# One filter pair and one unit's row bases computed on VectorE; evacuations, transfers and front steps reordered

## The chip, the cores and the metric

The kernel runs on all 8 cores of one Trainium2 chip, one image to each core and the whole filter to all. The metric is the device time of the slowest core in microseconds (us). Before the change it is 219.34 us (median of 3 runs, 219.26 to 219.35).

## The reference, cut to what matters

```python
# x: (8, 256, 80, 80) f32, W0: (256, 256, 3, 3), lora_A: (8, 256*9), lora_B: (256, 8)
def _gn(v, G=32, eps=1e-5):              # mean and variance over groups of 8 channels
    ...
def _L0_conv_ref(x, W0, lora_A, lora_B):
    base_out = conv3x3(x, W0)            # stride 1, padding 1
    low = conv3x3(x, lora_A.reshape(8, 256, 3, 3))
    delta = einsum('or,brhw->bohw', lora_B, low)
    return base_out + 2.0 * delta
x = x + _L0_conv_ref(_gn(x), W0, lora_A, lora_B)
```

## The kernel before

Each core normalizes its image by groups, convolves it with the filter into which the low-rank part has been merged, and adds the image. Channels are two halves `c` of 128 partitions; the 80 rows are two halves of 40, each ten tiles of four rows. A transform along the rows (six points for a tile of four output rows) replaces the three vertical taps: for every point there is a transformed filter of 3 x 256 columns and a transformed row for each tile. Two points with one "base" make a unit: `UNITS` are six of them, the ends (points 0 and 5) of image half 1 and of half 0, then pair A (points 1, 2) of both halves, then pair B (points 3, 4) of both. Products are in two parts of 16 bits: operands are rounded to f16 (`hi`) and what is left over is rounded again (`lo`), and hi*hi, hi*lo and lo*hi are summed. A unit has four products (two points by two halves of the output channels); a product is 36 matmuls of 400 columns in two of the eight PSUM banks. Unit n+1's product takes the banks of unit n's product of the same place, so TensorE waits for ScalarE to evacuate that one.

Every engine's list is written out by hand, and an instruction that waits holds up all that stands behind it on its engine.

TensorE: idle-time warm products, the low-rank products (line 1085), sums for the norms (1071, 1090), and all products of the convolution on line 1103. The first two units go by channel half (`FRONT`), since channel half 1 is normalized later; units 2 to 5 follow one after the other.

VectorE: statistics (707), merging of the low-rank part into the filter (`merge`, 698), bases (`start_transform`, 857), transformed rows (`end_transform`, 875, 882, 885), left-over parts of rows and filters (`round_lo`, 896, `lo_w`, 833), and the final sums of products into the image (`add_pair`, 911 to 926, `add_plane`, 958, `add_half_pair`, and lines 1046 and 1056 straight from PSUM).

ScalarE: its share of the statistics (`take_stats`, 463 and 468), centring (493), `hi` rounding of rows (`round_hi`, 541, `round_first_hi`, 549) and filters (`round_w`, 503), and all evacuations (`save_part`, 560, `copy_rest`, 576, `evacuate`, 586 and 588).

GpSimd issues accumulating transfers within the memory on the chip (`accum_op=ALU.add`): four that add the saved part of unit 1's products (`add_rest`, 432), the pairs' transformed filters (`add_even`, 421, and two in `add_odd`, 427), and, from unit 3 on, the bases (`add_far`, 438): ScalarE scales one row into `common` (`scale_near`, 526), and the transfer adds the other row. A filter pair needs a scaled copy by ScalarE (513), one transfer, two scaled copies (519) and two transfers. Pair A's is made at the start of the second channel half's work, pair B's during unit 3, through the buffer `spare`, which `copy_rest` uses before that.

SyncE's queue loads the low-rank operands, the image's first channel half in five transfers, the filter, and the other channel half, in this order, once GpSimd has written zeros that the low-rank operand needs.

ScalarE's list around unit 3 is, in this order: the copies of `copy_rest` with `scale_near` for unit 3 between them, `round_hi(3)`, `scale_near(4)`, `scale_even(1)`, two evacuations of unit 2, `scale_odd(1)` (which waits for a transfer), the third evacuation, four `round_w` of pair B (which wait for two transfers), the fourth evacuation, `scale_near(5)`, `round_hi(4)`, and, once VectorE has summed unit 2's products (`y_done`, because unit 3's evacuations reuse their slots), the four evacuations of unit 3.

Of the kernel before, what the change touches and what calls it, by code (L numbers as in the profile page):

```python
# [16 lines left out]
ALU = mybir.AluOpType  # L17
# [11 lines left out]
TAPS = 3  # L29
# [41 lines left out]
DMA_BASES = 3  # L71
# [54 lines left out]
def build(nc, x, w0t, lora_t, out):  # L126
# [3 lines left out]
    with ExitStack() as ctx:  # L130
# [115 lines left out]
        g_added = [[sem(f"g_added{m}{k}") for k in range(2)] for m in range(2)]  # L246
# [86 lines left out]
        def _(sp):  # L333
# [5 lines left out]
            def load_x(c):  # L339


                for n, (half, slot_row, r0, r1) in enumerate(((0, 1, 0, 20), (0, 21, 20, 40), (1, 1, 40, 60),
                                                              (1, 21, 60, 70), (1, 31, 70, 80))):
                    sp.dma_start(xs[:, half, c, slot_row:slot_row + r1 - r0, :].rearrange("p h w -> p (h w)"),
                                 x_v[c, :, r0 * W:r1 * W]).then_inc(x_loaded[c][n], 16)

            sp.wait_ge(zeros_ready, 1)
# [5 lines left out]
            load_x(0)  # L353
# [26 lines left out]
        def _(pool):  # L380
# [38 lines left out]
            def add_even(m):  # L419
                pool.wait_ge(even_scaled, m + 1)  # L420
                nc.gpsimd.dma_start(even, g_rows(0), accum_op=ALU.add).then_inc(even_added, 16)

            def add_odd(m):
                pool.wait_ge(even_added, 16 * (m + 1))
                for k, j in enumerate((PAIR_A, PAIR_B)[m]):
                    pool.wait_ge(odd_scaled, 2 * m + k + 1)
                    nc.gpsimd.dma_start(point_filter(j), even, accum_op=ALU.add).then_inc(g_added[m][k], 16)
# [24 lines left out]
            add_far(5, 0)  # L452
            add_far(5, 1)

        @block.scalar
        def _(act):
# [38 lines left out]
            def round_w(n):  # L495
# [3 lines left out]
                else:  # L499

                    m, k = divmod((n - FOLDED) // NC, 2)
                    act.wait_ge(g_added[m][k], 16)
                nc.scalar.activation(w_part(w_hi, n), g_tile(n), ACT.Identity, scale=w_scale[:]).then_inc(whi_ready, 1)  # L503

            def scale_even(m):

                if m:

                    for n in (2, 3):
                        act.wait_ge(rest_added[n], 16)  # L510
                    act.wait_ge(wlo_ready, FOLDED)
                act.wait_ge(merged, NC * MERGES)
                nc.scalar.activation(even, g_rows(2), ACT.Identity, scale=(A2, B2)[m]).then_inc(even_scaled, 1)

            def scale_odd(m):

                act.wait_ge(even_added, 16 * (m + 1))
                for j, scalar in zip((PAIR_A, PAIR_B)[m], ((PA, -PA), (PB, -PB))[m]):
# [26 lines left out]
            def round_first_hi(s, c):  # L545

                for k, (rows_there, count) in enumerate(((t_first, c + 1), (t_ready, done(s, c, 0)))):
                    act.wait_ge(rows_there, count)
                    nc.scalar.activation(u[:, s % 2, c, 0, tiles_of(0), k, :], t_rows[:, c, tiles_of(0), k, :],
                                         ACT.Identity, scale=row_scale[:, c:c + 1]).then_inc((hi_first, hi_ready)[k], 1)  # L550
# [11 lines left out]
            def copy_rest(n):  # L562
# [4 lines left out]
                if n < 2:  # L567

                    for k_there in range(2):
                        act.wait_ge(g_added[0][k_there], 16)  # L570
# [34 lines left out]
            round_first_hi(1, 0)  # L605
# [602 lines left out]
```

## Time and profile before

| What | Value |
|---|---|
| time, median of 3 runs | 219.34 us |
| profiled execution, its own time | 219.61 us |
| span of the slowest core (core 5) | 217.8 us |
| spans of the eight cores | 214.9 to 217.8 us |
| busy: TensorE matmul, VectorE, ScalarE, GpSimd | 181.2, 146.6, 102.6, 25.5 us |
| mean granted TensorE clock, core 5 | 0.937 |

The span runs from a core's first instruction to its last; the profiled execution's own time is 1.8 us longer than it. Busy time is the sum of the instructions of an engine, and a matmul that is streamed at a lower clock is busy for longer. The granted clock is the share of TensorE's full speed (2.4 GHz) that the chip gave in a stretch; 0.5 is its other level, 1.2 GHz.

### The profile page before, as it was taken

To read this page: it belongs to the slowest core of one execution; us is meant where nothing else is said; L and a number is where in the kernel's file an instruction comes from. 1 tells how busy PE (TensorE), PEld (TensorE's weight loads), DVE (VectorE), ACT (ScalarE), POOL (GpSimd) and SP (SyncE) were. 2 spreads that over 40 slices of the span, in tenths; PEclk is the share of its full clock that TensorE was granted. 3 is DMA by queue.
4 is the path that set the end of the run, shared out by engine and by line. 5 is a ranking of instruction groups with operands and counts; after the bars stand their busy time and mean duration, and the time that the engine had idled before them with its cause. 6 is when DMAs were issued, how large, how long until landed. Compare 5 with 4: busy or idle time off the path is not lost.

```text
span 217.8 us, 2376 instructions; the slowest of 8 cores (214.9 to 217.8 us)
## 1 busy us (share of the span) xinstructions
PE 181.2 (83%) x932; PEld 99.1 (45%) x932; DVE 146.6 (67%) x195; ACT 102.6 (47%) x107; POOL 25.5 (12%) x59
## 2 busy tenths in 40 slices
PE   6973889979999999999859929395049999999990
PEld 4422245535555555555425515142024555555570
DVE  2036979997859996032803301539999999999984
ACT  2756979598776897311850063690066111100000
POOL 4000002002004014600260040060000000000000
PEclk9999999999999999999988988859556999999999
DMA  3999991000806827997099839249600000077337
GB/s 76 254 285 327 329 345 54 0 2 0 144 3 124 165 41 138 163 171 94 0 134 156 155 53 192 45 64 161 79 2 0 0 3 0 0 301 301 144 160 301
DMA packets 12923, 27.04 MB, mean 124 GB/s; under 512 B 600, under 2 KB 8288, under 8 KB 12512
## 3 DMA queue, kind: packets, MB, share of 16 engines
q0 software_dynamic: 9984, 11.27, 34.2%
q1 hardware_dynamic: 2928, 15.62, 20.8%
q8 instruction: 7, 0.11, 0.2%
q14 instruction: 4, 0.03, 0.1%
HBM read 9.07 MB, written 6.55 MB: 72 GB/s over the span
## 4 chain that ended last, share of the span: by engine, by line
PE 30%; DMA 25%; DVE 20%; ACT 11%; issue 7%; POOL 3%; SPq 2%; DVEq 0%; ACTq 0%; POOLq 0%
PE ps L1103 28%; DMA spare<-w_full 7%; DMA common<-xs 6%; DMA xs<-x_dram 6%; DMA w_full<-spare 4%; DVE common L857 3%; ACT common L526 3%; DVE u L896 2%; DVE xs L926 2%; DMA prod<-spare 2%; POOL common L438 2%; DVE t_rows L875 2%; ACT u L541 2%; DVE xs L1056 2%; ACT prod L560 2%
## 5 line engine op out<-in xcount | busy, mean ns | idle before, releaser
L1103 PE MATMUL ps<-u,w_hi 128*128 128x395 f16 (+3 forms) x588 | 112.7, 351 | 24.0 <-ACT prod L588 22.2
L1103 PEld LDWEIGHTS ps<-u,w_hi 128*128 128x128 f16 x588 | 59.6, 103 | 73.6 <-ACT prod L588 24.2
L1103 PE MATMUL ps<-u,w_lo 128*128 128x395 f16 (+3 forms) x294 | 53.6, 329 | 0.0
L1103 PEld LDWEIGHTS ps<-u,w_lo 128*128 128x128 f16 x294 | 28.6, 98 | 20.2
L541 ACT ACTIVATE u<-t_rows,row_scale 128x1600 f16<-128x1600 f32 (+1 forms) x13 | 18.4, 1420 | 19.7 <-DVE t_rows L885 15.5
L896 DVE SCALAR_TENSOR_TENSOR u<-t_rows,row_scale,u 128x1600 f16<-128x1600 f32 (+1 forms) x15 | 23.0, 1546 | 5.2 <-ACT u L541 4.2
L882 DVE SCALAR_TENSOR_TENSOR t_rows<-common 128x800 f32<-128x800 f32 x8 | 7.9, 989 | 27.2 <-DMA common<-xs 27.2
L1085 PE MATMUL ps<-prod 16*128 16x512 f32 (+1 forms) x20 | 16.4, 995 | 1.5 <-DVE w_full L698 0.9
L588 ACT ACTIVATE prod<-ps,bias,evac_scale 128x800 f32<-128x800 f32 x12 | 11.4, 1010 | 13.0 <-DVE xs L926 13.0
L833 DVE SCALAR_TENSOR_TENSOR w_lo<-w_full,w_scale,w_hi 128x768 f16<-128x768 f32 x8 | 7.8, 1014 | 13.8 <-ACT w_hi L503 13.8
L707 DVE BATCH_NORM_STATS2 stats<-xs 128x6 f32<-128x400 f32 x16 | 8.2, 566 | 11.1 <-DMA xs<-x_dram 11.1
L438 POOL DMA_DIRECT2D common<-xs x6 | 10.2, 1784 | 30.0 <-ACT common L526 29.8
L857 DVE SCALAR_TENSOR_TENSOR common<-xs 128x400 f32<-128x400 f32 (+2 forms) x11 | 11.7, 1063 | 2.6 <-ACT xs L493 2.6
L493 ACT ACTIVATE xs<-xs,neg_mean 128x1600 f32<-128x1600 f32 (+4 forms) x7 | 10.8, 1542 | 2.0 <-DVE neg_mean L746 1.8
L586 ACT ACTIVATE prod<-ps,evac_scale 128x800 f32<-128x800 f32 x4 | 3.7, 928 | 16.9 <-PE ps L1103 16.9
L926 DVE SCALAR_TENSOR_TENSOR xs<-prod,xs 128x800 f32<-128x800 f32 x12 | 11.2, 986 | 0.0
L958 DVE TENSOR_TENSOR xs<-prod,xs 128x1600 f32<-128x1600 f32 x6 | 10.8, 1822 | 0.1
L503 ACT ACTIVATE w_hi<-w_full,w_scale 128x768 f16<-128x768 f32 x8 | 7.0, 926 | 8.0 <-DMA w_full<-spare 7.2
L1085 PEld LDWEIGHTS ps<-prod 16*128 16x128 f32 (+1 forms) x20 | 6.1, 324 | 10.0 <-issue 5.7
L1056 DVE SCALAR_TENSOR_TENSOR xs<-ps,evac_scale,xs 128x400 f32<-128x400 f32 (+2 forms) x20 | 9.4, 541 | 0.8 <-PE ps L1103 0.8
L519 ACT ACTIVATE w_full<-w_full 128x1536 f32<-128x1536 f32 x2 | 2.9, 1475 | 13.6 <-DMA spare<-w_full 13.6
L526 ACT ACTIVATE common<-xs 128x1600 f32<-128x1600 f32 x6 | 8.9, 1522 | 0.0
(101 smaller groups left out, 135.6 us busy)
## 6 DMA issues: line engine op xcount, KB each, us to landing
xs<-x_dram SPq DMA_DIRECT2D x6, 800.0 KB, 15.1
common<-xs POOLq DMA_DIRECT2D x6, 800.0 KB, 10.4
out_dram<-xs SPq DMA_DIRECT2D x3, 1600.0 KB, 5.3
xs<-x_dram SPq DMA_DIRECT2D x4, 400.0 KB, 16.9
prod<-spare POOLq DMA_DIRECT2D x4, 400.0 KB, 4.8
w_full<-w0t_dram SPq DMA_DIRECT2D x2, 768.0 KB, 15.8
spare<-w_full POOLq DMA_DIRECT2D x2, 768.0 KB, 10.8
prod<-spare POOLq DMA_DIRECT2D x2, 768.0 KB, 8.0
```

The source lines that it names most:

```text
L438: nc.gpsimd.dma_start(both_points(common[:, c]), two_rows(half, c, BASE_ROWS[pair][1], tiles_of(None)), accum_op=ALU.add).then_inc(far_add ...
L493: nc.scalar.activation(rows, rows, ACT.Identity, bias=neg_mean[:, c:c + 1]).then_inc(act_centred, 1)
L526: nc.scalar.activation(both_points(common[:, c]), two_rows(half, c, near, tiles_of(None)), ACT.Identity, scale=scalar).then_inc(near_scale ...
L541: nc.scalar.activation(flat(u[:, s % 2, c, 0, tiles_of(g)]), flat(t_rows[:, c, tiles_of(g)]), ACT.Identity, scale=row_scale[:, c:c + 1]).t ...
L588: nc.scalar.activation(dst, src, ACT.Identity, scale=evac_scale[:, j:j + 1], bias=bias[:, SHARE_OF[j], co:co + 1]).then_inc(prod_ready, 1)
L857: nc.vector.scalar_tensor_tensor(out=both_points(common[:, c, tiles], k), in0=two_rows(half, c, near, tiles, k), scalar=scalar, in1=two_ro ...
L896: nc.vector.scalar_tensor_tensor(out=flat(u[:, s % 2, c, 1, tiles_of(g)]), in0=flat(t_rows[:, c, tiles_of(g)]), scalar=row_scale[:, c:c + ...
L926: nc.vector.scalar_tensor_tensor(out=y, in0=plane(part[:, co, :]), scalar=scalar, in1=y, op0=ALU.mult, op1=ALU.add).then_inc(y_done, 1)
L958: nc.vector.tensor_tensor(y, part.rearrange("p c (t w) -> p c t w", w=W), y, ALU.add).then_inc(y_done, 1)
L1056: nc.vector.scalar_tensor_tensor(out=y, in0=src, scalar=evac_scale[:, at + row:at + row + 1], in1=y, op0=ALU.mult, op1=ALU.add).then_inc(y ...
L1085: nc.tensor.matmul(ps[:, DELTA_BANK[n], 0:cols], lora[0:rows, at:at + P], lora_bb[0:rows, 0:cols], start=True, stop=True).then_inc(delta_r ...
L1103: return nc.tensor.matmul(plane(ps[:, bank_of(k, co) + bank, 0:(t1 - t0) * W])[:, :, o0:o1], w[:, ci, UNITS[s][1][k], kw, co * P:(co + 1) ...
```

## The change

- Unit 3's bases (`DMA_BASES` 3 to 4) are computed by VectorE's `start_transform`, like those of units 0 to 2; only units 4 and 5 still use `scale_near` and `add_far`.
- Pair B's filters are made by three instructions on VectorE (`filter_step`), in place, after `transform(3)`; the transfers and scaled copies for them go.
- ScalarE's list around units 2 to 4 is reordered, and GpSimd's with it.
- In the front: the image's first quarter is queued ahead of the low-rank operands; ScalarE takes its statistics before the low-rank sums of squares; three merges come before the second half of the first transform; the second `round_first_hi` comes behind the filter's sums of squares; the first filter's middle tap is rounded by itself, and TensorE waits for that alone first; the saving of partial products stands between the two passes of `take_stats(1, 1)`; `centre(0, 1, 1)` comes before `round_hi(0, 1, 1)`.

```diff
-DMA_BASES = 3
+DMA_BASES = 4
...
+            load_x(0, range(1))
             sp.wait_ge(zeros_ready, 1)
...
-            load_x(0)
+            load_x(0, range(1, QUARTERS + 1))
...
-            add_even(0)
-            add_odd(0)
-            for n in range(3):
+            for n in range(PRODS):
                 add_rest(n)
-            add_far(3, 0)
-            add_rest(3)
-            add_far(3, 1)
-            add_far(4, 0)
-            add_far(4, 1)
-            add_even(1)
-            add_odd(1)
-            add_far(5, 0)
-            add_far(5, 1)
+            for s in range(DMA_BASES, len(UNITS)):
+                for c in range(NC):
+                    add_far(s, c)
...
+            take_stats(0, 0)
             act.wait_ge(lora_loaded, 3 * 16)
             lora_square_sum(0, 0, TAPS * TAPS)
             lora_square_sum(1, TAPS * TAPS, TAPS * TAPS + 1)
-            take_stats(0, 0)
...
-            round_first_hi(1, 0)
+            round_first_hi(1, 0, 0)
             for part in range(2):
                 w_square_sum(1, part)
+            round_first_hi(1, 0, 1)
             centre(1, 0, 0)
             act.wait_ge(w_scale_ready, 1)
-            round_w(0)
+
+            act.wait_ge(merged, 2)
+            middle = slice(CH, 2 * CH)
+            nc.scalar.activation(w_part(w_hi, 0)[:, middle], g_tile(0)[:, middle], ACT.Identity, scale=w_scale[:]
+                                 ).then_inc(w_middle, 1)
+            others = [w.rearrange("p (t n) -> p t n", t=TAPS)[:, 0:TAPS:2] for w in (w_part(w_hi, 0), g_tile(0))]
+            nc.scalar.activation(others[0], others[1], ACT.Identity, scale=w_scale[:]).then_inc(whi_ready, 1)
             round_w(1)
...
-            save_part(0)
-            save_part(1)
-            round_hi(0, 0, 1)
-            save_part(2)
-            save_part(3)
-            take_stats(1, 1)
-            scale_even(0)
+            def amid_stats():
+                save_part(0)
+                save_part(1)
+                round_hi(0, 0, 1)
+                save_part(2)
+                save_part(3)
+
+            take_stats(1, 1, amid_stats)
+            scale_even()
...
             centre(0, 1, 0)
+            centre(0, 1, 1)
             round_hi(0, 1, 1)
-            centre(0, 1, 1)
-            scale_odd(0)
+            scale_odd()
...
             copy_rest(2)
-            scale_near(3, 0)
             copy_rest(3)
-            scale_near(3, 1)
             for c in range(NC):
                 round_hi(3, c)
+            evacuate(2, *PRODUCTS[0])
             for c in range(NC):
                 scale_near(4, c)
-            scale_even(1)
-            for k, co in PRODUCTS[:2]:
-                evacuate(2, k, co)
-            scale_odd(1)
-            evacuate(2, *PRODUCTS[2])
             for n in range(FOLDED + 2 * NC, len(W_ORDER)):
                 round_w(n)
-            evacuate(2, *PRODUCTS[3])
+            for k, co in PRODUCTS[1:]:
+                evacuate(2, k, co)
+            for c in range(NC):
+                round_hi(4, c)
             for c in range(NC):
                 scale_near(5, c)
-            for c in range(NC):
-                round_hi(4, c)
...
+            def filter_step(step):
+
+                total, odd = (point_filter(j) for j in PAIR_B)
+                out, kh, scalar, other = ((odd, 2, PB * PB, g_rows(0)), (total, 1, PB, odd), (odd, 1, -PB, odd))[step]
+                if step == 0:
+
+                    dve.wait_ge(whi_ready, FOLDED)
+                    for k in range(2):
+                        dve.wait_ge(g_added[k], 16)
+                elif step == 1:
+                    dve.wait_ge(g_step, 1)
+                else:
+
+                    dve.wait_ge(g_ready, 1)
+                nc.vector.scalar_tensor_tensor(out=out, in0=g_rows(kh), scalar=scalar, in1=other, op0=ALU.mult,
+                                               op1=ALU.add).then_inc(g_ready if step else g_step, 1)
...
+            for n in range(3):
+                merge(n)
             start_transform(1, 0, 0, 1)
             end_transform(1, 0, 0, 1)
-            for n in range(3):
-                merge(n)
...
+                if s == 0:
+                    for step in range(3):
+                        filter_step(step)
...
-                                pe.wait_ge(whi_ready, 2 * ci + k + 1)
+                                if s == 1 and k == 0:
+                                    pe.wait_ge(w_middle, 1)
+                                else:
+                                    pe.wait_ge(whi_ready, 2 * ci + k + 1)
                             for kw in TAP_ORDER:
+                                if (s, ci) == (1, 0) and w is w_hi and g + hl + k + co == 0 and kw != 1:
+
+                                    pe.wait_ge(whi_ready, 1)
```

## Rows read from the trace of the kernel before

**Rows 1.** The waits of all engines: engine, line, releaser: total us, times, longest.
```profile
PE ps L1103 <- ACT prod L588: 22.2, 5, 11.0
```

**Rows 2.** Timeline of TensorE: start, us, instructions, [idle before, releaser].
```profile
95.64 4.23 PE L1103 MATMUL ps<-u,w_hi 128*128 128x400 f16 x24
...
101.74 4.23 PE L1103 MATMUL ps<-u,w_hi 128*128 128x400 f16 x24
...
111.11 5.92 PE L1103 MATMUL ps<-u,w_hi 128*128 128x400 f16 x24 [3.10 <-ACT prod L588]
...
160.90 7.15 PE L1103 MATMUL ps<-u,w_hi 128*128 128x400 f16 x24 [11.03 <-ACT prod L588]
```

**Rows 3.** Timeline of ScalarE, 108 to 162 us.
```profile
110.05 1.91 ACT L588 ACTIVATE prod<-ps,bias,evac_scale 128x800 f32<-128x800 f32 x2
125.51 2.86 ACT L519 ACTIVATE w_full<-w_full 128x1536 f32<-128x1536 f32 x2 [13.55 <-DMA spare<-w_full]
128.28 1.00 ACT L588 ACTIVATE prod<-ps,bias,evac_scale 128x800 f32<-128x800 f32 x1
134.11 1.76 ACT L503 ACTIVATE w_hi<-w_full,w_scale 128x768 f16<-128x768 f32 x2 [4.84 <-DMA w_full<-spare]
...
139.89 1.00 ACT L588 ACTIVATE prod<-ps,bias,evac_scale 128x800 f32<-128x800 f32 x1
...
159.82 3.75 ACT L588 ACTIVATE prod<-ps,bias,evac_scale 128x800 f32<-128x800 f32 x4 [13.04 <-DVE xs L926]
```

**Rows 4.** Timeline of VectorE, 73 to 215 us.
```profile
73.91 1.82 DVE L857 SCALAR_TENSOR_TENSOR common<-xs 128x1600 f32<-128x1600 f32 x1
...
81.29 3.67 DVE L896 SCALAR_TENSOR_TENSOR u<-t_rows,row_scale,u 128x1600 f16<-128x1600 f32 x2
...
95.03 0.99 DVE L882 SCALAR_TENSOR_TENSOR t_rows<-common 128x800 f32<-128x800 f32 x1 [10.06 <-DMA common<-xs]
...
121.58 0.99 DVE L882 SCALAR_TENSOR_TENSOR t_rows<-common 128x800 f32<-128x800 f32 x1 [3.53 <-DMA common<-xs]
...
135.08 1.95 DVE L833 SCALAR_TENSOR_TENSOR w_lo<-w_full,w_scale,w_hi 128x768 f16<-128x768 f32 x2 [11.60 <-ACT w_hi L503]
...
148.96 1.82 DVE L911 TENSOR_TENSOR prod<-prod 128x1600 f32<-128x1600 f32 x1
...
209.76 4.92 DVE L1056 SCALAR_TENSOR_TENSOR xs<-ps,evac_scale,xs 128x400 f32<-128x400 f32 x12 [0.79 <-PE ps L1103]
```

**Rows 5.** One group of instructions, of one shape: count | busy us, mean ns of one | idle before.
```profile
L526 ACT ACTIVATE common<-xs 128x1600 f32<-128x1600 f32 x6 | 8.9, 1522 | 0.0
```

**Rows 6.** Timeline of GpSimd, 107 to 113 us.
```profile
107.64 3.39 POOL L438 DMA_DIRECT2D common<-xs  x2 [16.54 <-ACT common L526]
110.44 1.80 POOL L421 DMA_DIRECT2D spare<-w_full  x1
```

**Rows 7.** Timelines of VectorE, ScalarE and TensorE in the front, 25 to 52 us.
```profile
25.11 1.88 DVE L698 SCALAR_TENSOR_TENSOR w_full<-ps,w_full 128x512 f32<-128x512 f32 x3
...
51.15 0.40 DVE L766 BATCH_NORM_AGGREGATE turn_in<-stats 128x2 f32<-128x54 f32 x1 [0.76 <-ACT prod L468]
...
30.62 1.76 ACT L503 ACTIVATE w_hi<-w_full,w_scale 128x768 f16<-128x768 f32 x2 [0.82 <-DVE w_scale L827]
...
31.70 5.21 PE L1103 MATMUL ps<-u,w_hi 128*128 128x400 f16 x24 [0.68 <-ACT w_hi L503]
```

**Rows 8.** Chain that ended last, its link by the image's load: start us, us, what.
```profile
5.39 12.36 DMA xs<-x_dram
```

**Rows 9.** Stretches: us, then busy us (and instructions) by engine, PEclk, DMA share, GB/s.
```profile
2.00:4.00 2.00, 2.00 (x11) 1.44 (x10) 1.40 (x6) 0.23 (x2) 0.95 (x21) 1.00 0.38 77
4.00:6.00 2.00, 1.42 (x5) 0.68 (x4) 0.00 (x0) 0.65 (x1) 0.00 (x0) 1.00 0.81 203
```

**Rows 10.** One stretch of dense matmuls on core 7, columns as in rows 9.
```profile
90.00:105.00 15.00, 15.00 (x91) 8.68 (x89) 4.07 (x5) 1.79 (x2) 1.68 (x1) 1.00 0.99 132
```

**Rows 11.** Granted TensorE clock by slices of 5.4 us, from the page.
```profile
PEclk9999999999999999999988988859556999999999
```

More of the change, by code:

```diff
@@ L245, in build @@
         odd_scaled = sem("odd_scaled")
-        g_added = [[sem(f"g_added{m}{k}") for k in range(2)] for m in range(2)]
+        g_added = [sem(f"g_added{k}") for k in range(2)]
+        g_step = sem("g_step")
+        g_ready = sem("g_ready")
+        w_middle = sem("w_middle")
         part_done = sem("part_done")
@@ L337, in load_w, with load_x @@
                                  ).then_inc(w_loaded[c][part], 16)
-            def load_x(c):
+            def load_x(c, which=range(QUARTERS + 1)):
                 for n, (half, slot_row, r0, r1) in enumerate(((0, 1, 0, 20), (0, 21, 20, 40), (1, 1, 40, 60),
                                                               (1, 21, 60, 70), (1, 31, 70, 80))):
+                    if n not in which:
+                        continue
                     sp.dma_start(xs[:, half, c, slot_row:slot_row + r1 - r0, :].rearrange("p h w -> p (h w)"),
                                  x_v[c, :, r0 * W:r1 * W]).then_inc(x_loaded[c][n], 16)
+            load_x(0, range(1))
             sp.wait_ge(zeros_ready, 1)
@@ L416, in _ @@
             copy_halo(1)
[L419 to L427, printed above, removed]
+            pool.wait_ge(even_scaled, 1)
+            nc.gpsimd.dma_start(even, g_rows(0), accum_op=ALU.add).then_inc(even_added, 16)
+            pool.wait_ge(even_added, 16)
+            for k, j in enumerate(PAIR_A):
+                pool.wait_ge(odd_scaled, k + 1)
+                nc.gpsimd.dma_start(point_filter(j), even, accum_op=ALU.add).then_inc(g_added[k], 16)
             def add_rest(n):
@@ L543, in round_hi, with round_first_hi @@
                                      ).then_inc(hi_ready, NG if g is None else 1)
[L545 to L550, printed above, removed]
+            def round_first_hi(s, c, k):
+                act.wait_ge(*((t_ready, done(s, c, 0)) if k else (t_first, c + 1)))
+                nc.scalar.activation(u[:, s % 2, c, 0, tiles_of(0), k, :], t_rows[:, c, tiles_of(0), k, :],
+                                     ACT.Identity, scale=row_scale[:, c:c + 1]).then_inc((hi_first, hi_ready)[k], 1)
             def save_part(n):
@@ L631, in _ @@
             act.wait_ge(scale_ready, 2)
[L632 removed]
+            for k in range(2):
+                round_first_hi(0, 1, k)
             centre(0, 1, 0)
+            centre(0, 1, 1)
             round_hi(0, 1, 1)
[L635 to L636 removed]
+            scale_odd()
             for c in range(NC):
@@ L699, in merge @@
                                                op0=ALU.mult, op1=ALU.add).then_inc(merged, 1)
+            def filter_step(step):
[3 more added lines that the diff above has]
+                    dve.wait_ge(whi_ready, FOLDED)
+                    for k in range(2):
+                        dve.wait_ge(g_added[k], 16)
[5 more added lines that the diff above has]
+                                               op1=ALU.add).then_inc(g_ready if step else g_step, 1)
             def take_pieces(c, which):
```

23 lines of the change are left out of this document (10 added, 13 removed).

## The prediction

> **What bounds the kernel now.** I read the table of waits first. Its largest entry on TensorE [rows 1] is five stops on ScalarE's evacuations, 22.2 us. The timeline of TensorE says where [rows 2]: from 111 us on, between the products of units 2, 3 and 4, the first of 3.10 us, the last of 11.03. They cost twice, because the granted clock falls in them: nine of the eleven slices from 109 to 169 us are below 0.9, down to 0.5, the level of 1.2 GHz, and all others are at 0.9 or more [rows 11]. So the next product streams its first 24 matmuls in 5.92 to 7.15 us where 4.23 is usual [rows 2]. One of the five is 0.2 us, in the front (22.2 less the four behind 108 us); four long ones at 1.7 to 2.9 us each are 7 to 12 us more, taken as 9.5. So 31.5 us of TensorE's time go behind 108 us.
>
> The reason stands in ScalarE's timeline [rows 3]. At 110.05 it evacuates two products of unit 2, then stands 13.55 us before `scale_odd` at 125.51, for a transfer; the third evacuation at 128.28 and the fourth at 139.89 come behind that wait and the wait for pair B's filters (4.84 before 134.11). TensorE needs their banks. VectorE cannot start the sum of unit 2 before the fourth and before `round_lo(4)`: it begins at 148.96 [rows 4], and the first evacuation of unit 3, which needs its slots, starts at 159.82 [rows 3]. That is the 11.03 us stop. The work itself is not the limit: a product takes 6.10 us (95.64 to 101.74 [rows 2]), a unit 24.4.
>
> **The middle, part by part.** Removed from ScalarE: three scaled copies for pair B and two `scale_near`. Removed from the transfer queue: three filter transfers and two bases. Every evacuation of unit 2 now stands behind work whose inputs come from VectorE, not from a transfer.
>
> Added on VectorE: two `start_transform` at 1.82 us (73.91 [rows 4]) and three filter steps. No 1536-column step of this kind is in the trace; by columns it is 1.75 us, and with the wait of each for the one before I take 1.8, bounded by 1.75 and 2.0; 5.4 us together. What hides it: VectorE was done at 84.96 us (81.29 + 3.67) and idle for 10.06 until the first transfer for unit 3 landed at 95.03 [rows 4].
>
> Now the times, in the old clock, with the front's gain left out. VectorE is free at 85.0; unit 3's two transforms at 3.65 each (a base and two rows: twice 1.82) end at 92.3, the filters at 97.7, `round_lo(3)` at 101.4 (3.67 for two). ScalarE rounds unit 3's last rows at 92.3 and then evacuates unit 2's first product: 94.9. Two `scale_near` at 1.52 [rows 5] end at 98.0. The four `round_w` at 0.88 (134.11 [rows 3]) have their filters by then: 101.5. Unit 2 ends on TensorE at 108.0 (111.11 less 3.10 [rows 2]), so its products end at 89.7, 95.8, 101.9 and 108.0: all evacuations but the last are at hand before unit 3 begins, and the last runs at 108.0. Unit 3 follows unit 2 with no stop.
>
> Next in line is unit 4. It needs an evacuated unit 3, hence the sum of unit 2, hence `round_lo(4)` ahead of it on VectorE, hence `add_far(4)`. Before, the two transfers for unit 4 were issued from 107.64 [rows 6], and the second row of inputs was worked on at 121.58 [rows 4]: 13.9 us. Now the first can be issued at 96.7 (0.3 after its `scale_near`), so the second lands at 110.6. Bounds of this step: 11 us, as two transfers that share the engines could do without the filter transfer issued at 110.44, and 18 us, 15.1 (110.44 [rows 6] to 125.51 [rows 3], a transfer beside others) and 2.9 for the issue of two. I take 13.9, the same pair in the same order. After it: two rows of points (1.9), four `lo_w` (3.8, twice 1.95 less overlap, 135.08 [rows 4]), two `round_lo` (3.67): VectorE starts the sum of unit 2 at 120.0, against 148.96. The sum took 10.9 us until unit 3 could be evacuated (148.96 to 159.82), so the first evacuation is at 130.9 and done at 131.8; TensorE ends unit 3 at 108.0 + 24.4 = 132.4. It fits with 0.6 us to spare, so unit 4 starts there too without a stop. Units 4 and 5 take 48.8: TensorE ends at 181.2, against 212.6 before (160.90 + 48.8 + 2.9). VectorE worked through from 148.96 to 214.68 (209.76 + 4.92) with little idle time (0.79 at the end [rows 4]): the same list from 120.0 ends at 184.7 to 185.7. The span ended 3.1 us behind VectorE (217.8 less 214.68). By VectorE the span is 188, by TensorE 181.2 + 2.1 (VectorE's lag behind it before) + 3.1 = 186.4. Both limits lie close; a gain on one alone would not show.
>
> **The front.** The chain starts with the load of the image [rows 8], which ends at 17.75. The DMA engines were idle 0.62 of the stretch 2 to 4 us and 0.19 of 4 to 6 [rows 9]: 1.6 us of transfer time that the quarter queued 1.8 us earlier can fill. Bounds 0 (the loads share 16 engines, the low-rank operands now come later and ten products of TensorE hang on them) and 1.6; I take 1.4. The three merges took 25.11 to 26.99 [rows 7]; the two instructions now behind them took 1.1 us, so merges, norms and filter scale come 1.1 earlier. ScalarE's waits are not longer for it. The first rounding, at 30.62, is one third of its size, but TensorE's second tap waits for the rest of it, so I count nothing for that; TensorE's first product, at 31.70, comes at 29.2. Bounds of this order part: 0.5 and 1.6. The passes of `take_stats(1, 1)` let ScalarE work where it waited for TensorE, so the statistics at 51.15 [rows 7], where VectorE had stood 0.76 us for them, come some 3 us earlier, enough for the earlier TensorE: this saves nothing by itself, it keeps the front's gain from being lost at the second channel half. Its cover gone (statistics as late as before), up to 2.5 us are lost again. The moved `round_first_hi` and `centre(0, 1, 1)` fall in stretches where VectorE has other work; taken as 0, within 0.5 either way.
>
> **The sum.** Before, 219.61 in the profiled execution. Off go 22.0 (four stops), 9.5 (the clock behind them), and 2.5 (front): 185.6 by TensorE. Pieces that start early in the front bring VectorE's list forward by more than TensorE's (3 against 2.5), so by it the time is 188 - 3 + 1.8 (around the span) = 186.8. The median of the runs lies 0.3 under the profiled execution: 185.3 and 186.5, and I say 186.0.
>
> **A rule that speaks against it.** All eight cores ran dense matmuls from 90 to 105 us at a granted clock of 1.00 (one of eight alike rows [rows 10]); the stops then broke this off. With the change the dense stretch is about 150 us long instead of some 60, and no row shows one so long. The Trainium skill (TensorE: Matmul & The Clock Gate, Seeing it yourself) says that a current limit takes a die to 13/16 of the full clock while three or more of its cores run dense matmuls. By it TensorE's 149 us would be 183 and the time some 220 (an estimate from that page); the rows show nothing of it, neither there nor after 170 us [rows 11].
>
> **Rivals.**
> 1. The transfers for unit 4 land late (the 18 us bound): VectorE's list starts 4 us later, 124, TensorE stops 3.5 us ahead of unit 4 and its clock falls for some 2 us, and the end goes by VectorE: 190. For it: transfers beside others took 15.1. Against: nothing else uses that queue then.
> 2. The front gains nothing, because the load ends when it did or the second channel half is late: 188.5. For it: the DMA engines are full from 6 us on. Against: rows 9.
> 3. Slower than before: the granted clock. TensorE's 149 us from its first product to its last leave 33 us to lose, so a mean granted clock under 149 / (149 + 33) = 0.82 in them eats the whole gain. At 0.75, about the mean of the slices from 109 to 169 us [rows 11], the time is 186 + 50 = 236; half of the stretch so is 211. For it: TensorE works without a pause on all cores for longer than any row shows. Against: 1.00 in the dense stretch on every core [rows 10], and the low slices all lie behind stops.
> 4. The transfers are quick (11 us), so TensorE alone sets the end, the front gives all of its bounds (3.2 in place of 2.5), and the clock's part is 10.5: 183.6.
> 5. That the edit does not do what it says: pair B's filters come late on VectorE (97.7 against unit 2's end at 108.0 leaves 10 us); then `round_w` blocks the evacuations as before. At a cost of 5 us beyond that cover: 192.
>
> **How the numbers follow.** Forecast 186.0 with 0.60, rival 1 0.13, rival 2 0.12, rival 3 0.04 (half of it slower than before), rival 4 0.07, rival 5 0.04. The range reaches to rivals 4, 2 and 1: 182.5 to 191. About 0.2% is what a measurement of this kernel can tell from no change; faster 0.97, the same 0.01, slower 0.02.
>
> **What would show it.** Right: no stop of TensorE over 1 us behind 108 us and granted clock 1.00 there; no evacuation on ScalarE behind a transfer; filter steps of 1.8 us ending 10 us before unit 2 does; the sum of unit 2 starting near 117 us (120 less the front's 3); the first product near 29.2 us. Wrong: a stop ahead of unit 4 (rival 1), `round_w` waiting for VectorE (5), a lower clock in dense stretches (3), the first product at 31 (2).

## The result, and the profile after

The changed kernel takes 187.63 us (median of 186.36, 187.42, 187.84 and 216.40) against 219.34 (219.26 to 219.82): a ratio of 0.8531, 95% interval 0.8485 to 0.8577. The forecast was 186.0 us, range 182.5 to 191.0. In the run of 216.40 us, as in some of the experiments, the cores of one die showed a mean granted clock of 0.79 to 0.84, and such runs are left out of the ratios and, unless it is said, of the medians below, so that the changed kernel's is 187.42 us here. The profiled execution took 186.36 us with a span of 184.1 (cores 183.5 to 184.1); the rows below are of core 0, the slowest. The experiments ran on other chips. There the kernel before took 227.9 to 228.4 us, with most of its cores at a mean granted clock of 0.83 to 0.89. So the experiments are held against the changed kernel on those chips (187.05 us) or against cores whose clock agrees.

The page: busy time of each engine, and the granted clock by slices of 4.6 us, which answers [rows 11].

```profile
PE 171.6 (93%) x932; PEld 96.9 (53%) x932; DVE 155.0 (84%) x200; ACT 95.5 (52%) x103; POOL 18.3 (10%) x54
...
PEclk9955555999999999999999999999999999999998
```

TensorE is busy for 93% of a span that is 33.7 us shorter. The low slices behind 109 us are gone. Here there are low ones from 9 to 32 us, which core 5 of the kernel before did not have [rows 11]; I come back to them.

The waits, against [rows 1] (22.2 us, 5 times, longest 11.0). The first is ScalarE's longest on VectorE; the second is TensorE's only stop on ScalarE.

```profile
ACT prod L579 <- DVE xs L940: 13.5, 1, 13.5
...
PE ps L1120 <- ACT prod L551: 1.0, 1, 1.0
```

Timeline of TensorE, against [rows 2] and the last of [rows 7].

```profile
8.63 9.63 PE L1102 MATMUL ps<-prod 16*128 16x512 f32 x12 [3.90 <-DMA prod<-lora_dram]
18.19 0.59 PE L1088 MATMUL ps<-turn_in,group_ones 128*128 128x2 f32 x2
...
29.23 5.92 PE L1120 MATMUL ps<-u,w_hi 128*128 128x400 f16 x24 [0.57 <-DVE w_full L695]
...
43.12 1.18 PE L1120 MATMUL ps<-u,w_hi 128*128 128x400 f16 x6
45.26 3.53 PE L1120 MATMUL ps<-u,w_hi 128*128 128x400 f16 x18 [0.96 <-ACT prod L551]
...
105.56 4.23 PE L1120 MATMUL ps<-u,w_hi 128*128 128x400 f16 x24
...
129.96 4.23 PE L1120 MATMUL ps<-u,w_hi 128*128 128x400 f16 x24
...
178.39 0.58 PE L1120 MATMUL ps<-u,w_lo 128*128 128x160 f16 x6
```

From 46 us to the end at 178.97 no row has a wait. Units 3 and 4 begin at 105.56 and 129.96, 24.40 apart, and every 24 matmuls in between take 4.23 us.

Timeline of ScalarE, against [rows 3].

```profile
90.49 1.00 ACT L579 ACTIVATE prod<-ps,bias,evac_scale 128x800 f32<-128x800 f32 x1
91.39 2.95 ACT L518 ACTIVATE common<-xs 128x1600 f32<-128x1600 f32 x2
94.25 3.40 ACT L500 ACTIVATE w_hi<-w_full,w_scale 128x768 f16<-128x768 f32 x4
97.55 1.00 ACT L579 ACTIVATE prod<-ps,bias,evac_scale 128x800 f32<-128x800 f32 x1
...
105.76 1.02 ACT L579 ACTIVATE prod<-ps,bias,evac_scale 128x800 f32<-128x800 f32 x1 [5.08 <-PE ps L1120]
...
127.15 2.84 ACT L579 ACTIVATE prod<-ps,bias,evac_scale 128x800 f32<-128x800 f32 x3 [13.49 <-DVE xs L940]
```

The 13.55 us on a transfer are gone; the first two evacuations and the four `round_w` follow one another without a wait, and the last waits for TensorE, not TensorE for it. The 13.49 us ahead of unit 3's evacuation look like the old wait of 13.04 [rows 3], and cost nothing now: its first evacuation is done at about 128.1, unit 3 ends on TensorE at 129.96.

Timeline of VectorE, against [rows 4].

```profile
88.75 5.33 DVE L712 SCALAR_TENSOR_TENSOR w_full<-w_full 128x1536 f32<-128x1536 f32 x3
...
101.75 0.99 DVE L896 SCALAR_TENSOR_TENSOR t_rows<-common 128x800 f32<-128x800 f32 x1 [4.07 <-DMA common<-xs]
...
107.17 0.99 DVE L896 SCALAR_TENSOR_TENSOR t_rows<-common 128x800 f32<-128x800 f32 x1 [3.53 <-DMA common<-xs]
...
116.29 1.82 DVE L925 TENSOR_TENSOR prod<-prod 128x1600 f32<-128x1600 f32 x1
...
171.42 9.44 DVE L1073 SCALAR_TENSOR_TENSOR xs<-ps,evac_scale,xs 128x400 f32<-128x400 f32 x20
```

The three filter steps take 1.78 us each where VectorE had stood for 10.06; the sum of unit 2 starts at 116.29, not 148.96. Before, TensorE had released the last group of final additions after a wait of 0.79 us [rows 4]; now all twenty run as one block on core 0, done at 180.86, 1.9 us behind TensorE. On five of the other cores a wait of 0.2 to 0.5 us for TensorE is left there.

GpSimd, against [rows 6]: the two transfers for unit 4, and no filter transfer behind them.

```profile
93.21 3.41 POOL L441 DMA_DIRECT2D common<-xs  x2 [7.48 <-ACT common L518]
```

The second one's rows are worked on at 107.17: 13.96 us from the first issue, as before (13.9).

Stretches on core 0, columns as in [rows 9]; the last answers [rows 10].

```profile
2.00:4.00 2.00, 2.00 (x11) 1.45 (x10) 1.40 (x6) 0.23 (x2) 0.95 (x21) 1.00 0.92 211
4.00:6.00 2.00, 0.73 (x4) 0.18 (x2) 0.00 (x0) 0.00 (x0) 0.00 (x0) 1.00 1.03 276
...
45.00:180.00 135.00, 133.58 (x804) 78.09 (x804) 123.37 (x134) 60.71 (x58) 14.02 (x11) 1.00 0.45 94
```

The quarter fills the transfer engines from 2 us on (0.92 for 0.38, then 1.03 for 0.81). The granted clock is 1.00, 2.4 GHz, over 135 us, and the same row says 1.00 on the seven other cores.

### The profile page after: what moved, and what is told of

It reads as the page before. It is cut to its first block, busy times and chain, and to the rows that moved or that the text cites. A ratio compares the mean times of both kernels' runs of the same rounds, so it can differ in the third digit from the quotient of the medians.

```text
span 184.1 us, 2372 instructions; the slowest of 8 cores (183.5 to 184.1 us)
## 1 busy us (share of the span) xinstructions
PE 171.6 (93%) x932; PEld 96.9 (53%) x932; DVE 155.0 (84%) x200; ACT 95.5 (52%) x103; POOL 18.3 (10%) x54
## 4 chain that ended last, share of the span: by engine, by line
DVE 50%; PE 16%; DMA 10%; issue 10%; ACT 10%; POOL 1%; DVEq 0%; SPq 0%; ACTq 0%; POOLq 0%
PE ps L1102 9%; PE ps L1120 7%; DMA common<-xs 7%; DVE xs L940 6%; DVE u L910 5%; DVE common L871 4%; DVE xs L1073 4%; ACT u L533 4%; DVE xs L967 4%; DVE xs L972 4%; DVE xs L1063 4%; DMA prod<-lora_dram 4%; DVE t_rows L899 3%; DVE t_rows L896 2%; DVE w_lo L847 2%
## 5 line engine op out<-in xcount | busy, mean ns | idle before, releaser
L1120 PE MATMUL ps<-u,w_hi 128*128 128x395 f16 (+3 forms) x588 | 104.4, 333 | 1.7 <-ACT prod L551 1.0
L1120 PEld LDWEIGHTS ps<-u,w_hi 128*128 128x128 f16 x588 | 57.6, 99 | 44.2 <-ACT prod L551 2.1
L871 DVE SCALAR_TENSOR_TENSOR common<-xs 128x1600 f32<-128x1600 f32 (+2 forms) x13 | 15.3, 1179 | 0.2 <-ACT xs L488 0.2
L896 DVE SCALAR_TENSOR_TENSOR t_rows<-common 128x800 f32<-128x800 f32 x8 | 7.9, 989 | 7.7 <-DMA common<-xs 7.6
L441 POOL DMA_DIRECT2D common<-xs x4 | 6.8, 1832 | 23.4 <-ACT common L518 23.4
L889 DVE SCALAR_TENSOR_TENSOR t_rows<-xs,common 128x400 f32<-128x400 f32 (+2 forms) x9 | 8.1, 897 | 0.3
L1063 DVE SCALAR_TENSOR_TENSOR xs<-ps,evac_scale,xs 128x800 f32<-128x800 f32 x8 | 7.8, 1043 | 0.1
L899 DVE SCALAR_TENSOR_TENSOR t_rows<-common 128x800 f32<-128x800 f32 x8 | 7.9, 985 | 0.0
```

Source lines behind the costliest of these rows:

```text
L871: nc.vector.scalar_tensor_tensor(out=both_points(common[:, c, tiles], k), in0=two_rows(half, c, near, tiles, k), scalar=scalar, in1=two_ro ...
L896: nc.vector.scalar_tensor_tensor(out=t_rows[:, c, :, 0, :], in0=common[:, c, :, 0, :], scalar=p, in1=common[:, c, :, 1, :], op0=ALU.mult, ...
L899: nc.vector.scalar_tensor_tensor(out=t_rows[:, c, :, 1, :], in0=common[:, c, :, 0, :], scalar=-p, in1=common[:, c, :, 1, :], op0=ALU.mult, ...
L1063: nc.vector.scalar_tensor_tensor(out=y, in0=src, scalar=evac_scale[:, at + row:at + row + 1], in1=y, op0=ALU.mult, op1=ALU.add).then_inc(y ...
L1120: return nc.tensor.matmul(plane(ps[:, bank_of(k, co) + bank, 0:(t1 - t0) * W])[:, :, o0:o1], w[:, ci, UNITS[s][1][k], kw, co * P:(co + 1) ...
```

## The experiments

The question was which part carries how much, and whether the prediction's reasons (cover, transfers, two limits close together) hold, or whether some other part does the work.

### The front alone

All edits of the front made to the kernel before, the middle left as it was (the diff is cut to the loads, the statistics and the merges):

```diff
+            load_x(0, range(1))
             sp.wait_ge(zeros_ready, 1)
...
-            load_x(0)
+            load_x(0, range(1, QUARTERS + 1))
...
+            take_stats(0, 0)
             act.wait_ge(lora_loaded, 3 * 16)
...
+            take_stats(1, 1, amid_stats)
...
+            for n in range(3):
+                merge(n)
             start_transform(1, 0, 0, 1)
             end_transform(1, 0, 0, 1)
-            for n in range(3):
-                merge(n)
```

> The kernel before with the edits of the front alone (quarter first, statistics ahead of the low-rank sums, merges earlier, first filter in two pieces, saves between the two passes, centring ahead). If the front's gain is carried through the stops of the middle, since their transfers are issued from work that hangs on the front: 216 to 217 us, first product near 29.2 us, all four stops behind 105 us still there with 22 us in sum. Rival, the stops swallow it because the transfers end where they did: 219 us.

Measured: 225.05 us against 228.15, ratio 0.987 (0.983 to 0.991), 3.1 us less. TensorE on core 4:

```profile
106.90 4.24 PE L1117 MATMUL ps<-u,w_hi 128*128 128x400 f16 x24 [1.70 <-ACT prod L591]
...
125.01 6.98 PE L1117 MATMUL ps<-u,w_hi 128*128 128x400 f16 x24 [5.73 <-ACT prod L591]
...
136.55 5.92 PE L1117 MATMUL ps<-u,w_hi 128*128 128x400 f16 x24 [2.52 <-ACT prod L591]
...
156.50 6.61 PE L1117 MATMUL ps<-u,w_hi 128*128 128x400 f16 x24 [11.99 <-ACT prod L591]
```

The 216 to 217 us expected were meant against 219.3: 2.3 to 3.3 us less, which is what came. The four stops stand, 21.9 us in sum (22.0 before, by the prediction). The first product comes at 29.0 to 29.5 on the eight cores (30.1 to 31.9 before). The front's gain passes through the stops: the transfers that set them are issued earlier too (the pair for unit 4 at 103.44 here, 107.64 before [rows 6]), and the sum of unit 2 starts at 144.3 in place of 147.7 (medians of the cores).

### The middle alone

The changed kernel with the front's edits undone (the diff above, turned round).

> The changed kernel with the front as it was before: only unit 3's bases and pair B's filters on VectorE and the new order of evacuations and transfers. If the two halves of the change add up: 189.5 to 190.5 us, first product at 31.7, no stop behind 105 us. Rival, the middle needs the front's earlier VectorE (0.6 us to spare ahead of unit 4 by the prediction): a stop ahead of unit 4 and 192 us or more.

Measured: 190.38 us, ratio 0.835 (0.833 to 0.837): as expected, and 3.3 above the changed kernel. The two halves add up. TensorE and VectorE on core 5:

```profile
31.69 5.80 PE L1107 MATMUL ps<-u,w_hi 128*128 128x400 f16 x24 [0.68 <-ACT w_hi L497]
```
```profile
119.86 1.81 DVE L912 TENSOR_TENSOR prod<-prod 128x1600 f32<-128x1600 f32 x1
```

This is the start of the sum of unit 2, which the prediction, without the front's gain, had at 120.0. No stop of TensorE follows, on any of the eight cores.

### ScalarE's order alone

The kernel before, only with the evacuations of unit 2, and `round_hi(4)`, put ahead of what waits for pair B's transfers:

```diff
-            for c in range(NC):
-                round_hi(3, c)
+            round_hi(3, 0)
+            evacuate(2, *PRODUCTS[0])
+            round_hi(3, 1)
...
             scale_even(1)
-            for k, co in PRODUCTS[:2]:
+            for k, co in PRODUCTS[1:]:
                 evacuate(2, k, co)
             scale_odd(1)
-            evacuate(2, *PRODUCTS[2])
+            for c in range(NC):
+                round_hi(4, c)
             for n in range(FOLDED + 2 * NC, len(W_ORDER)):
                 round_w(n)
-            evacuate(2, *PRODUCTS[3])
```

> The kernel before with ScalarE's order alone changed: all four evacuations of unit 2 stand ahead of the second step of pair B's filters, nothing is moved to VectorE. If the filters' lateness is the cause and the blocked evacuations only its first sign: unit 3 follows unit 2 without a stop, but unit 4 waits some 24 us for the sum of unit 2, which stands behind the filters' left-over parts on VectorE; 214 to 216 us. Rival, the order is the cause by itself: 190 to 196 us.

Measured: 214.76 us, ratio 0.942 (0.940 to 0.944). TensorE, core 0, its only stop behind 90 us:

```profile
155.81 6.33 PE L1102 MATMUL ps<-u,w_hi 128*128 128x400 f16 x24 [23.75 <-ACT prod L588]
```

Four stops of 22 us have become one of 23.75 (23.4 to 24.1 on the other cores). The order lets unit 3 start; but pair B's filters still arrive as late (their `round_w` at 133.34, 134.11 before [rows 3]), the sum of unit 2 starts at 143.88, and all of it is paid ahead of unit 4. The order alone is not the cure. That it is needed beside the rest is the prediction's working; no run leaves it out.

### The fourth unit's bases by transfer

The changed kernel, with the bases of unit 3 made by `add_far` again:

```diff
-DMA_BASES = 4
+DMA_BASES = 3
...
-            for n in range(PRODS):
+            for n in range(3):
                 add_rest(n)
-            for s in range(DMA_BASES, len(UNITS)):
+            add_far(3, 0)
+            add_rest(3)
+            add_far(3, 1)
+            for s in range(4, len(UNITS)):
```

> The changed kernel with unit 3's bases made by ScalarE and transfers again. If the bases' move is needed: the filter steps and unit 4's transfers start some 11 us later, the sum of unit 2 begins near 128 us in place of 116, TensorE stops some 9 us ahead of unit 4; 197 to 199 us. Rival, moving the filters was enough: 187 to 189 us.

Measured: 206.29 us as the median of all four runs (205.93 to 214.77), and 205.93 in the profiled execution, where cores 2 and 3 set the end at a mean granted clock of 0.87 and 0.93. Cores 4 to 7, at 0.97 to 0.98, have spans of 194.1 to 196.6 us, so the slowest of them would make 198.9 with the 2.3 us around the changed kernel's span. That is an estimate; no ratio can be given. TensorE, core 0 (span 196.0):

```profile
138.68 7.13 PE L1125 MATMUL ps<-u,w_hi 128*128 128x400 f16 x24 [8.34 <-ACT prod L582]
```

The sum of unit 2 starts at 126.75 there (128 expected), and the stop ahead of unit 4 is back. Some 12 us hang on the bases (198.9 less 187.05). The kernel with the order alone (214.8) differs from this one by the filters on VectorE and by the front, 3.3 us; so the filters are worth about 12.6 (214.8 less 198.9 less 3.3), worked out and not run by themselves. The order's own part depends on what it is held against: 4.6 us against the 219.3 of the first chip, 13.4 against the 228.15 of its own.

### The front, piece by piece

The changed kernel four times: as it is; with the low-rank operands first again (`load_x(0)` whole behind them, their squares ahead of `take_stats(0, 0)`); with the three merges behind the transform again; with both passes of `take_stats(1, 1)` behind the saves again.

> The changed kernel once more, as the measure for the three beside it on the same chip: 186.4 to 187.8 us, span near 184.

> The changed kernel with the low-rank operands queued first again and their sums of squares ahead of the statistics. If the quarter fills idle transfer time and the rest follows: 1.2 to 1.5 us more than the changed kernel, first product near 30.5 us, low-rank products from 5.3 us on. Rival, the later low-rank operands take back what the earlier image gives (low-rank products end at 18.2 us, just when the first sums are wanted): 0 to 0.4 us more.

> The changed kernel with the first three merges behind the second half of the first transform, as before. If the merges end last in the chain to the filter's scale: 1.1 us more, first product near 30.3 us. Rival, the sums of squares on ScalarE end last: within 0.3 us.

> The changed kernel with both passes of the last statistics behind the four saves. If VectorE's list sets the end from there on: the statistics end 1.4 to 1.9 us later and so does the kernel, 1.4 us more. Rival, TensorE covers it (its third piece of work starts at 56.8 us, the rows for it would be there at 55.4): within 0.3 us.

| kernel | us | ratio to before, 95% | aggregate | sums on TensorE | first product | sum of unit 2 |
|---|---|---|---|---|---|---|
| as changed | 187.05 | 0.8195 (0.8180 to 0.8209) | 17.2 | 18.0 | 29.05 | 115.5 |
| quarter not first | 187.62 | 0.8224 (0.8211 to 0.8237) | 18.2 | 18.7 | 29.70 | 115.6 |
| merges behind | 188.02 | 0.8235 (0.8221 to 0.8248) | 17.2 | 18.0 | 30.09 | 116.7 |
| statistics behind | 187.30 | 0.8208 (0.8196 to 0.8221) | 17.0 | 17.7 | 28.72 | 115.9 |
| front undone | 190.38 | 0.8348 (0.8325 to 0.8371) | 18.2 | 18.8 | 30.98 | 118.5 |

The four last columns are starts in the profiled execution, medians of the eight cores. The quarter brings VectorE's aggregate of the first statistics 1.0 us earlier, but the group's sums on TensorE only 0.7, and the time 0.6, nearer to the rival (0 to 0.4) than to the 1.2 to 1.5 expected. TensorE on core 5, as changed:

```profile
9.43 9.75 PE L1102 MATMUL ps<-prod 16*128 16x512 f32 x12 [4.70 <-DMA prod<-lora_dram]
19.11 0.59 PE L1088 MATMUL ps<-turn_in,group_ones 128*128 128x2 f32 x2
```

and with the quarter not first:

```profile
5.54 7.79 PE L1099 MATMUL ps<-prod 16*128 16x512 f32 x12 [1.03 <-DMA prod<-lora_dram]
18.70 0.56 PE L1085 MATMUL ps<-turn_in,group_ones 128*128 128x2 f32 x2 [5.37 <-DVE turn_in L753]
```

Below, TensorE stands 5.37 us and the sums follow the aggregate (18.15) by 0.55. Above, the low-rank operands land behind the quarter, their products end at 19.18, and the sums, whose input is there at 17.95, queue behind them: on this core the load's whole gain is given back on TensorE, by the medians 0.3 of 1.0 us. The merges cost 1.0 us when they are moved back (1.1 expected), and show as a wait on TensorE (core 5):

```profile
24.36 2.92 PE L1102 MATMUL ps<-prod 16*128 16x512 f32 x4 [0.87 <-DVE w_full L695]
```

The statistics, put back, start VectorE's second aggregate 1.3 us later (49.2 against 47.9), and 0.4 of that reaches the sum of unit 2; the time is 0.2 more, and the two intervals overlap. One by one the three pieces are 1.8 us (0.6, 1.0, 0.2) of the 3.3 that the whole front gives.

### The filter steps twice

Three further steps of the same size behind the three, their results unused:

```diff
                     for step in range(3):
                         filter_step(step)
+                    for step in range(3):
+                        more_step(step)
```

> The changed kernel with three more VectorE instructions of the filter steps' size behind them, their results not used. If VectorE's wait for unit 4's transfers covers the filters (4.07 and 3.53 us idle ahead of the two landings): no difference, 186.4 to 187.8 us, the idle time gone. Rival, VectorE's list has no slack because it sets the end: 5.4 us more.

Measured: 186.70 us (186.57 to 187.64), ratio 0.820 (0.818 to 0.822), no difference. VectorE on core 5:

```profile
89.11 5.34 DVE L713 SCALAR_TENSOR_TENSOR w_full<-w_full 128x1536 f32<-128x1536 f32 x3
94.36 5.33 DVE L721 SCALAR_TENSOR_TENSOR w_lo<-w_full 128x1536 f16<-128x1536 f32 x3
99.61 3.68 DVE L921 SCALAR_TENSOR_TENSOR u<-t_rows,row_scale,u 128x1600 f16<-128x1600 f32 x2
...
107.09 0.99 DVE L907 SCALAR_TENSOR_TENSOR t_rows<-common 128x800 f32<-128x800 f32 x1 [2.00 <-DMA common<-xs]
```

In the changed kernel VectorE waited 4.07 and 3.53 us for the two transfers (core 0). The 5.33 added have filled the first wait and 1.5 us of the second; 2.00 are still left. The sum of unit 2 starts when it did (115.4 against 115.5, medians of the cores).

### VectorE's limit loosened

`lo_w` of pair B ahead of the transform of unit 4 (first diff); then, besides, 32 early products in place of 16 (second); then, besides, ScalarE's four saves and VectorE's pieces ahead of the second rounding (third).

```diff
+                if s == 1:
+                    lo_w_pair(2)
                 if s + 3 < LAST:
                     for c in range(NC):
                         transform(s + 3, c)
...
-                if s == 1:
-                    lo_w_pair(2)
```
```diff
-EARLY_BANK, EARLY_PRODUCTS = 7, 16
+EARLY_BANK, EARLY_PRODUCTS = 7, 32
```
```diff
-                save_part(0)
-                save_part(1)
+                for n in range(PRODS):
+                    save_part(n)
                 round_hi(0, 0, 1)
-                save_part(2)
-                save_part(3)
...
-            take_pieces(1, range(4, 6))
+            take_pieces(1, range(4, len(DVE_PIECES[1])))
             round_lo(0, 0, 1)
-            take_pieces(1, range(6, len(DVE_PIECES[1])))
```

> The changed kernel with pair B's left-over filter parts ahead of unit 4's rows on VectorE, in the time in which it waits for the transfers. The sum of unit 2 starts 3.8 us earlier (112.5 in place of 116.3). If TensorE ends with VectorE (its last product ended 0.2 us ahead of VectorE's use of it): 0 to 0.5 us less. Rival, VectorE alone sets the end: 3.8 us less.

> The same with 32 early products in place of 16, so that TensorE works until close to the low-rank operands' landing at 8.6 us. If the pause of 3.9 us there is what leaves some cores at a granted clock of 0.50 until 33 us: the clock stays at 1.00, the first 24 matmuls of the convolution take 4.7 to 5.1 us in place of 5.9 on those cores, and with VectorE ahead the kernel is 0.5 to 1.2 us faster than the changed one. Rival, the clock has another cause or the low-rank products are late for it: no difference.

> The kernel with pair B's left-over filter parts ahead of unit 4's rows and 32 early products, and in it all four saves of unit 1's products ahead of the rounding of unit 0's second rows, with VectorE's last two pieces of statistics ahead of that row's left-over part. The one stop of TensorE that is left in the changed kernel, 0.96 us at 45 us behind the third save, should go. If TensorE sets the end once VectorE's list has slack: 0.7 to 1.0 us less than without this, near 185.8 us. Rival, the rounding that comes 0.8 us later delays VectorE's statistics and with them the second channel half: no difference.

The first: 187.02 us, ratio 0.820 (0.819 to 0.821), no difference. VectorE on core 7:

```profile
112.55 1.82 DVE L925 TENSOR_TENSOR prod<-prod 128x1600 f32<-128x1600 f32 x1
...
176.11 4.92 DVE L1073 SCALAR_TENSOR_TENSOR xs<-ps,evac_scale,xs 128x400 f32<-128x400 f32 x12 [0.79 <-PE ps L1120]
```

The sum of unit 2 comes 3.3 us earlier (112.2 for 115.5, medians of the cores), and at the end VectorE stands 0.79 us for TensorE, on all eight cores, as it did before the change. TensorE ends when it did (178.6 against 178.3, medians). It is the plainest view of two limits that lie together: time given to VectorE alone ends in a wait for TensorE.

The second: 186.52 us, ratio 0.818 (0.816 to 0.819). I had expected the granted clock to stay at 1.00; it falls to 0.50 all the same, on all eight cores, only later. TensorE on core 6, first with 16 early products, then with 32:

```profile
8.39 9.54 PE L1102 MATMUL ps<-prod 16*128 16x512 f32 x12 [3.67 <-DMA prod<-lora_dram]
17.86 0.59 PE L1088 MATMUL ps<-turn_in,group_ones 128*128 128x2 f32 x2
```
```profile
7.65 6.15 PE L1102 MATMUL ps<-prod 16*128 16x512 f32 x12 [1.22 <-DMA prod<-lora_dram]
16.80 0.56 PE L1088 MATMUL ps<-turn_in,group_ones 128*128 128x2 f32 x2 [3.00 <-DVE turn_in L756]
```

The twelve low-rank products took 9.5 to 9.8 us on every core of the first kernel, and 5.0 to 8.2 on seven of eight with 32 (9.75 on the other); the sums no longer queue behind them on those, and the first product comes 0.4 us earlier (28.84 for 29.27). So what it gains, 0.5 us, comes by another way than expected, by undoing the quarter's harm. Its interval just touches that of the first of these three and overlaps the changed kernel's, so the gain is not clear. That the further early products shorten the low-rank ones is not certain either: in the kernel before, with 16, these took 6.5 to 7.5 us on three of the eight cores and 9.75 on five.

The third: 185.99 us (185.88 to 186.53), ratio 0.815 (0.813 to 0.818), the fastest: 1.1 us under the changed kernel, whose interval lies above it. That the three edits together gain is shown; the third's own 0.5 us (0.7 to 1.0 expected) is not clear, as its interval overlaps the second's. The 0.96 us stop at 45 us is gone on all eight cores (TensorE, core 3):

```profile
43.94 4.83 PE L1117 MATMUL ps<-u,w_hi 128*128 128x400 f16 x24
```

These 24 matmuls took 5.67 us in the changed kernel with the stop inside them (43.12 to 48.79); 4.83 in place of 4.23 says that 0.6 is still lost among them.

## Why the prediction was right, and where not

**The bound.** Right. The four stops are gone, and the granted clock is at 0.9 or more in all slices behind 32 us but the last. TensorE ends at 178.97; the working has 181.2 less the front's 2.5, 178.7.

**The middle.** Each time on the way came out: filter steps 1.78 us for 1.8; transfers 13.96 for 13.9; sum of unit 2 at 116.29 for 117, and 10.86 us to unit 3's evacuation for 10.9. The room there is 1.9 us, not 0.6: the front brings VectorE 0.5 us further forward than TensorE, and it was 0.7 earlier still. That the steps are hidden is shown by doubling them, and that the bases' transfers had to go by giving them back; the filters' transfers were given back only together with the bases, in the run of the order alone. The order of ScalarE by itself moves the wait, which the step "next in line is unit 4" says, and that run bears out.

**The two limits.** VectorE's list takes 64.6 us from the sum of unit 2 to the end (64.7 to 65.7 forecast), VectorE ends 1.9 behind TensorE (2.1), the span 3.2 behind that (3.1). "A gain on one alone would not show" is what the earlier `lo_w` found: VectorE 3.3 us ahead, and no difference in the time.

**The front.** The whole was about right (3.1 and 3.3 us in the two runs that isolate it, for 2.5 on TensorE and 3 on VectorE). The first product, 29.23 for 29.2, fits closer than it should: 29.2 was worked out from core 5's 31.70, and by the medians of the cores it moved from 31.26 to 29.17, 2.1 us and not 2.5. The split was wrong, and that its terms add up to about the whole is luck:
- The quarter was taken at 1.4 us; it is 0.6 in the time, 0.65 at the first product. The load comes 1.0 earlier, and then the low-rank products, named in the bounds ("ten products of TensorE hang on them"; the rows have twelve) but given no price, end too late for the sums. I should have put the 9.75 us of these products behind the later landing: 8.6 + 9.6 is 18.2, past the aggregate's end.
- The merges were taken at 1.1; they are 1.0 at the first product and 1.0 in the time.
- The cover of `take_stats(1, 1)` gone was to cost up to 2.5 us; it cost 0.2. The statistics are later by 1.3, of which 0.4 is left at the sum of unit 2; what takes up the rest was not traced.
- The rest of the front, taken as 0 within 0.5, then holds up to 1.5 us of the whole. Little of it lies ahead of the first product: quarter and merges are 1.7 of the 1.9 us there. Behind it, VectorE's second aggregate comes 2.5 us later with the whole front undone (50.4 against 47.9), 1.3 with the passes alone put back. Which of the pieces (the second `round_first_hi` behind the squares, `centre` moved, the first filter rounded in parts) carries the rest, or whether undoing one piece alone is softened by the others, was not tried and stays open.

**The sum.** The profiled execution was forecast at 186.3 (186.0 and 0.3) and took 186.36. That it fits to 0.1 us is luck in part, as it was the fastest of the runs. The median of 187.42 lies 1.1 above it, not 0.3 under: the last term, how a profiled execution stands to the median, was read from one execution of before and does not carry over. This is where the 1.4 us between 186.0 and 187.42 lie.

**The rivals.** Late transfers (190), a front that gains nothing (188.5), quick transfers (183.6) and late filters (192) each fell by a row above: 13.96 us, 29.23, 13.96 again, and filters done at 94.0, 11.5 us ahead of unit 2's end on TensorE (10 forecast). The granted clock is 1.00 in the 135 us that the rival needed below 0.82. The Trainium skill (TensorE: Matmul & The Clock Gate, Seeing it yourself) has 13/16 for dense matmuls on three or more cores of a die; this trace does not agree, with 1.00 on all eight. Rows near 13/16 stand in two of the experiments, the front alone and the bases by transfer (below).

## What to carry to other kernels

List for each engine what stands behind a wait for a transfer, and move whatever frees another engine's buffers ahead of it; then work out at once what that engine will wait for next, because the wait goes to the end of the same chain (22 us became 23.75) unless its inputs come earlier too. When two engines end within 2 us of each other, size a gain on both. A load that is put first puts another last: price the work that hangs on the one displaced, on its own engine.

## What the runs showed of the hardware

**The clock in the front.** From 10 to 30 us the granted clock is 0.50, 1.2 GHz, on five of the eight cores of the changed kernel, having fallen between 6 and 10 us; the first 24 matmuls of the convolution then take 5.45 to 5.99 us on these cores (5.92 on core 0, at 29 us) and 4.71 to 5.07 on the three others. I had not foreseen it, but it is not new: the kernel before has 0.50 from 10 to 30 us on cores 0, 2 and 7, and core 5, of which the rows of before are, has 1.00. TensorE's stand of 3.9 us there is not shown to be the cause, as those three cores stood 0.6 to 0.8 us ahead of the low-rank products. The record and the durations do not agree everywhere: core 2 of the changed kernel has 1.00 there, and its twelve products took 9.75 us as well, while core 0 of the kernel before took 6.50 with the clock falling to 0.50. From 10 to 12 us, core 2 of the changed kernel, then core 2 with 32 early products:

```profile
10.00:12.00 2.00, 2.00 (x4) 0.78 (x3) 1.30 (x3) 2.00 (x3) 0.00 (x0) 1.00 0.95 277
```
```profile
10.00:12.00 2.00, 2.00 (x7) 0.79 (x5) 1.55 (x4) 2.00 (x3) 0.00 (x0) 1.00 0.97 293
```

Four products in one, seven in the other, both under a recorded 1.00: what made them slow is not in that column, and stays open.

**Stretches at 0.81.** In the kernel with the front alone, core 0 and then core 4 from 175 to 200 us, both busy without a gap:

```profile
175.00:200.00 25.00, 25.00 (x123) 13.23 (x122) 20.88 (x21) 2.20 (x3) 0.00 (x0) 0.81 0.29 124
```
```profile
175.00:200.00 25.00, 25.00 (x149) 14.46 (x148) 24.72 (x26) 1.85 (x2) 0.00 (x0) 1.00 0.32 132
```

0.81 lies between the two levels; 24 matmuls take 5.10 us in it, 4.23 at 1.00. The kernel with the bases by transfer has it too, on cores 2 and 3 and not on cores 0 and 1 of the same die; core 2 and then core 0:

```profile
155.00:180.00 25.00, 25.00 (x123) 13.23 (x122) 21.85 (x22) 2.78 (x3) 0.00 (x0) 0.81 0.27 112
```
```profile
155.00:180.00 25.00, 25.00 (x149) 14.46 (x148) 24.45 (x24) 1.85 (x2) 0.00 (x0) 1.00 0.32 132
```

In both kernels all cores came out of the same stops. Why some then had 0.81 stays open.
